# Attention's preparation of three sequences moved into the expert rounds, and the last routing moved up three slots

**Profile.** One profiled execution on the slowest core, in us unless ns is written; L12 is line 12 of the kernel. 1 busy time (PEld: TensorE's weight loads), 2 busy tenths in 40 slices (PEclk: granted clock), 3 DMA queues, 4 the chain that ended last, 5 costly groups with the idle time before them and its releaser, 6 DMA issues.

```text
span 594.4 us, 10516 instructions
## 1 busy us (share of the span) xinstructions
PE 478.3 (80%) x3243; PEld 293.8 (49%) x3243; DVE 403.9 (68%) x1312; ACT 284.1 (48%) x527; POOL 284.1 (48%) x403
## 2 busy tenths in 40 slices
PE   3687878987898999985659989989999648579970
PEld 3654556766643444432423444435455127579970
DVE  4789738998456888875697887888885324424551
ACT  1567696662453444440223676677777322112330
POOL 4210028997302886663640275675845510634661
PEclk9988799999899999996765999999999756959995
DMA  8700000000605343300793023233100120131212
GB/s 355 181 1 1 0 2 2 1 1 1 248 40 132 101 106 105 99 33 1 176 208 43 2 69 96 61 105 83 29 5 3 38 68 6 42 95 46 72 54 71
DMA packets 27789, 41.34 MB, mean 70 GB/s; under 512 B 3372, under 2 KB 19692, under 8 KB 27212
## 3 DMA queue, kind: packets, MB, share of 16 engines
q1 hardware_dynamic: 23576, 31.33, 18.8%
q0 software_dynamic: 4160, 9.35, 5.4%
HBM read 27.98 MB, written 12.48 MB: 68 GB/s over the span
## 4 chain that ended last, share of the span: by engine, by line
PE 50%; DVE 17%; POOL 10%; ACT 7%; issue 7%; DMA 4%; another core or an unknown queue 2%; SPq 0%; DVEq 0%; POOLq 0%; ACTq 0%
PE ps L1739 5%; PE ps L1741 5%; PE ps L1728 5%; PE ps L1843 4%; PE ps L1950 4%; PE ps L1959 3%; PE ps L1757 3%; DVE rows L437 3%; PE ps L1829 3%; PE ps L1566 2%; PE ps L1798 2%; POOL qk_parts L332 2%; DVE st L418 2%; DVE moe L1301 2%
## 5 line engine op out<-in xcount | busy, mean ns | idle before, releaser
L1301 DVE CUSTOM_DVE_ANT_0 moe<-ps,const 128x512 bf16<-128x512 f32 (+3 forms) x256 | 110.6, 486 | 10.0 <-PE ps L1798 9.7
L836 ACT ACTIVATE arena<-ps 128x256 f32<-128x256 f32 (+3 forms) x128 | 86.4, 701 | 44.7 <-PE ps L1829 40.7
L507 POOL TENSOR_TENSOR arena<-arena 128x512 f32<-128x512 f32 x32 | 51.7, 1617 | 54.1 <-DVE arena L1219 53.9
L1798 PE MATMUL ps<-arena 48*128 48x128 bf16 (+3 forms) x256 | 55.7, 328 | 10.7 <-DVE arena L1301 4.7
L1843 PE MATMUL ps<-arena 128*32 128x512 f32 (+3 forms) x512 | 50.9, 471 | 2.2 <-ACT arena L836 1.9
L1829 PE MATMUL ps<-arena 51*128 51x128 bf16 (+3 forms) x256 | 52.5, 313 | 0.0
L1824 PE MATMUL ps<-bconst 64*128 64x64 bf16 x512 | 45.4, 196 | 6.2 <-ACT arena L836 5.1
L635 POOL DMA_INDIRECT tokens_y<-arena,token_at x30 | 29.1, 969 | 44.0 <-DVE arena L1448 39.7
L883 ACT ACTIVATE arena<-ps 128x512 f32<-128x512 f32 x30 | 17.8, 597 | 61.9 <-PE ps L1950 37.8
L1798 PEld LDWEIGHTS ps<-arena 48*128 48x128 bf16 x256 | 16.8, 97 | 55.7 <-DVE arena L1301 31.9
L1950 PE MATMUL ps<-arena 128*128 128x128 f32 x240 | 36.5, 300 | 8.3 <-DVE arena L1435 7.6
(11 more groups left out here) (246 smaller groups left out, 1115.5 us busy)
## 6 DMA issues: line engine op xcount, KB each, us to landing
arena<-expert_weights SPq DMA_DIRECT2D x32, 256.0 KB, 3.4
arena<-moe_in SPq DMA_DIRECT2D x1, 4100.0 KB, 12.5
qk_parts<-arena SPq DMA_DIRECT2D x24, 128.0 KB, 2.4
qk_parts<-arena POOLq DMA_DIRECT2D x24, 128.0 KB, 2.4
arena<-qk_parts POOLq DMA_DIRECT2D x32, 96.0 KB, 2.5
arena<-qk_parts SPq DMA_DIRECT2D x8, 288.0 KB, 6.1
slots_x<-zeros SPq DMA_DIRECT2D x1, 1980.0 KB, 21.4
arena<-slots_x SPq DMA_DIRECT2D x6, 330.0 KB, 4.3
```

Source lines behind the costliest of these rows:

```text
L507: pool.tensor_tensor(yacc[:, ts], yacc[:, ts], pr[:, i % 2, :], ALU.add).then_inc(sem("yacc"), 1)
L836: act.activation(pt[:, u % 4, :, 0:n], ps[:, 4 + 2 * k:6 + 2 * k, 0:n], ACT.Exp, scale=ATT_SCALE).then_inc(sem("probs"), 1)
L1301: v.tensor_tensor_reduce(out=junk[:, done % 2, 0:n], in0=ps[:, k, col:col + n], in1=w["mask"][:, (3 - qt) * P:4 * P], scale=1.0, scalar=3 ...
L1798: mm = pe.matmul(ps[:, k, col:col + n], qaug[lo:lo + KR, b % 2, 2 * g + j // 2, qt * P:(qt + 1) * P], kaug[lo:lo + KR, b % 2, 2 * g + j // ...
```

**Starting point.**

| | us |
|---|---|
| median of the runs | 593.41 |
| lowest, highest run | 590.1, 596.58 |
| profiled execution, its own time | 596.51 |
| its span | 594.4 |
| TensorE busy | 478.3 (80%) |
| VectorE busy | 403.9 (68%) |
| ScalarE, GpSimd busy | 284.1 (48%) each |
| mean granted TensorE clock | 0.887 of full |

**Computes.**

```python
x = x + ga * mamba(norm(x)*(1+ca) + sa)              # layer 0: state space mixer
h = norm(x)*(1+cb) + sb
# layer 0 experts: all 8 are computed for every token, the two best are kept
for e in range(8):
    y += (silu(xs@w1[e].T + b1[e]) @ w2[e].T + b2[e]) * (xs@w3[e].T + b3[e]) * chosen[e]
x = x + gb * (y + shared(h))
# layer 1: attention of 16 heads of width 8, rope, causal
h = norm(x)*(1+ca1) + sa1
q, k, v = rope(h@Wq.T), rope(h@Wk.T), h@Wv.T
x = x + ga1 * (softmax(q@k.T/sqrt(8)) @ v) @ Wo.T
# layer 1 experts: one of 8 per token (hidden width 512), weighted with the softmax of the two best
x = x + gb1 * w_top1 * expert[top1](norm(x)*(1+cb1) + sb1)
```

**Modification.**

- The steps between the rounds and attention, for sequences 0, 1 and 2, go into the rounds of the sequence after them: transpose of the gated sum in round e = 2, of the normed rows in e = 4, and for sequences 0 and 1 the projections in e = 5 and 6 and the values in e = 7. The first group's row maxima (step 0) go into rounds 24 to 31. Sequence 3's residual, norm and transposes go into attention's steps 0 and 1.
- These matmuls use the two PSUM banks that the rounds leave free, in turn.
- The gating goes from VectorE to ScalarE.
- The pieces of q and k are written after the spreads of rounds 18, 20, 21 (sequence 0) and 28, 30, 31 (sequence 1), the reads of sequence 0 after those of 23, 25, 27 and 29.
- Buffers move, so that nothing lies on what the rounds still read; for that the 4100 KB of layer 1's expert weights are loaded in four parts in attention's steps 10 to 13 instead of ahead of the rounds.
- In steps 13 to 15 the router's work of the first half goes some three slots up, and after attention the first two blocks go ahead of the last sequence's router.

```diff
+        PARTS_AFTER = {18: ((0, 0),), 20: ((0, 1),), 21: ((0, 2),), 28: ((1, 0),), 30: ((1, 1),), 31: ((1, 2),)}
...
-        ROUTER_AT = {(13, 7): ("h4T", 0), (14, 1): ("h4T", 1), (14, 4): ("logits", 0), (14, 6): ("ranks", 0)}
+        ROUTER_AT = {(13, 5): ("h4T", 0), (13, 7): ("h4T", 1), (14, 1): ("logits", 0), (14, 4): ("ranks", 0)}
...
             sp.wait_ge(sem("x1"), NT)
-            sp.dma_start(packed["moe1"][:, :], moe1_in).then_inc(sem("ld_moe1"), 16)
...
                     .then_inc(sem(f"spread{i % SPREADS}"), 16)
+                for n, part in PARTS_AFTER.get(i, ()):
+                    parts_out(sp, n, 0, part)
+                    parts_out(sp, n, 1, part)
+                if i == 23:
+                    relayout(sp, "aug_first0", 0, slice(0, 2))
+                elif i in (25, 27, 29):
+                    relayout(sp, "aug0", 0, slice(i - 23, i - 21))
+            relayout(sp, "aug_first1", 1, slice(0, 2))
+            relayout(sp, "aug_first1", 1, slice(2, 8))
...
+                if s in (10, 11, 12, 13):
+                    cs = slice((s - 10) * later // 4, (s - 9) * later // 4)
+                    sp.dma_start(packed["moe1"][:, cs], moe1_in[:, cs]).then_inc(sem("ld_moe1"), 16)
...
             for i in range(32):                                  # GpSimd
                 n, e = divmod(i, E0)
+                if n >= 1 and e == 2:
+                    ln_rstd(pool, 3, n - 1)
+                if 1 <= n < 3 and e in (5, 6):
+                    rotate(2 * (n - 1) + e - 5)
+                if 1 <= n < 3 and e == 7:
+                    rest(2 * (n - 1))
+                if n >= 2 and e == 0:
+                    rest(2 * (n - 2) + 1)
+                if n >= 2 and e in (1, 2):
+                    last_part(2 * (n - 2) + e - 1)
                 pool.wait_ge(sem("pr"), i + 1)
...
+                if n >= 1:                                       # ScalarE, at the end of a round
+                    if e == 1:
+                        gated(n - 1)
+                    if e == 4:
+                        x3_T(n - 1)
+                if 1 <= n < 3 and e == 7:
+                    values(n - 1)
+                    part_hi(n - 1, 0)
+                if n >= 2 and e in (0, 1, 2):
+                    (part_hi, part_mid, part_mid)[e](n - 2, (1, 0, 1)[e])
...
                 if i >= 1:                                       # VectorE
                     product(i - 1)
+                n, e = i // E0 - 1, i % E0
+                if 0 <= n < 3:
+                    if e == 2:
+                        residual(n)
+                    if e == 3:
+                        ln_apply(v, 3, x, xn, n)
+                if 0 <= n < 2 and e in (5, 6):
+                    rope(n, 2 * (e - 5))
+                    rope(n, 2 * (e - 5) + 1)
+                if 24 <= i < 32:
+                    for u in at_slot[i - 24]:
+                        maximum(0, u)
...
                 if i >= 1:                                       # TensorE
                     expert_out(i - 1)
+                n, e = i // E0 - 1, i % E0
+                if n >= 0:
+                    if e == 2:
+                        y0_T(n)
+                    if e == 4:
+                        x3_T(n)
+                if 0 <= n < 2:
+                    if e in (5, 6):
+                        project(n, 2 * (e - 5))
+                        project(n, 2 * (e - 5) + 1)
+                    if e == 7:
+                        project_values(n)
+                if i >= 24:
+                    for u in at_slot[i - 24]:
+                        scores(0, u)
...
-            h4_T(3)                                              # TensorE, after attention
             block_in(0)
             block_in(1)
-            logits(1)
             block_hidden(0)
             block_step(1)
+            h4_T(3)
+            block_step(2)
+            logits(1)
+            block_step(3)
             ranks(1)
```

More of the change, by code:

```diff
@@ L890, in _ @@
                         weighted(it - 1)
-                    if i == 2 and 0 <= it + 1 < 16:
+                    if i == 3 and 0 <= it + 1 < 16:
                         s = it + 1
@@ L913, in _ @@
             attention_T(B - 1)
+            gelu(0)
+            gelu(1)
             h4_T(3)
-            for n in range(0, 6):
+            for n in range(2, 6):
                 gelu(n)
@@ L1324, in attn_out @@
                     .then_inc(sem("x3"), 1)
-            for j in range(4):
-                rope(1, j)
-            ln_apply(v, 3, x, xn, 2)
-            ln_apply(v, 3, x, xn, 3)
             def slot_step(sem_name, n, ins):
@@ new lines, in project_values, with scores @@
+            def project_values(b):
+                k = ring_bank("va", b)
+                for i in range(TPB):
+                    t = TPB * b + i
+                    mm = pe.matmul(ps[:, k, i * P:(i + 1) * P], hT[:, t * P:(t + 1) * P], w["wv"], start=True,
+                                   stop=True)
+                mm.then_inc(sem("ring_ps"), 1)
+            def scores(s, i):
+                b, g = divmod(s, QG)
+                if b >= 2 and i == 0:
+                    pe.wait_ge(sem("aug_group"), 64 * (QG * (b - 2) + g + 1))
+                elif g == 0 and i == 0:
+                    pe.wait_ge(sem(f"aug_first{b}"), 128)
+                elif b == 0 and g == 1 and i == 0:
+                    pe.wait_ge(sem("aug0"), 192)
+                k = ring_bank("mx", s, i)
+                col = 0
+                for qt, j in units[i]:
+                    n = P * (qt + 1)
+                    lo = HALF * (j % 2)
+                    mm = pe.matmul(ps[:, k, col:col + n],
+                                   qaug[lo:lo + KR, b % 2, 2 * g + j // 2, qt * P:(qt + 1) * P],
+                                   kaug[lo:lo + KR, b % 2, 2 * g + j // 2, 0:n], start=True, stop=True)
+                    col += n
+                mm.then_inc(sem("ring_ps"), 1)
@@ new lines, in y0_T, with x3_T @@
+            def y0_T(n):
+                k = ring_bank("y0T", n)
+                pe.wait_ge(sem("y0"), n + 1)
+                for i in range(TPB):
+                    mm = pe.transpose(ps[:, k, i * P:(i + 1) * P], yacc[:, n * S + i * P:n * S + (i + 1) * P], ident)
+                mm.then_inc(sem("ring_ps"), 1)
+            def x3_T(n):
+                k = ring_bank("x3T", n)
+                pe.wait_ge(sem("ln_out"), NT * 2 + TPB * (n + 3))
+                for i in range(TPB):
+                    mm = pe.transpose(ps[:, k, i * P:(i + 1) * P], xn[:, TPB * n + i, :], ident)
+                mm.then_inc(sem("ring_ps"), 1)
```

358 lines of the change are left out of this document (152 added, 206 removed).

**Forecast.** TensorE was taken to bound the rounds without a gap, and a chain the stretch before attention. 596.5 - 42.4 + 22 + 3.5 + 1.3 - 4.5 = 576.4, or 573.3 on the median's scale; forecast 574 us, range 559 to 587.

**After the run.** New time over old: 0.9614, so faster.

The changed kernel takes 569.75 us (median of 10 runs, 568.09 to 574.33), the kernel before beside it 593.08 (10 runs): the ratio is 0.9614, 95% interval 0.9576 to 0.9653, so 23 us faster. The forecast was 574, the range 559 to 587. The profiled execution took 568.15, its span is 565.9 us and its mean granted clock 0.914 (596.51, 594.4 and 0.887 before).

A forecast was written before the change was run, and what follows sets the result against it.

The forecast's parts named there:

- behind the last product: Between the rounds' last product and attention's first transposed scores: 9.3 of 51.7 us stay, so -42.4 us.
- loads in the rounds: Expert rounds: the moved work lengthens them by +22 us, the sum of the longer engine loads; bounds +16.3 and +25.5.
- GpSimd's hold: In the rounds: GpSimd's additions delay VectorE's normed rows, one addition per sequence, 3 x 1.27 = 3.8 us.
- SyncE's queue: Rounds: spreads queued behind the pieces' writes arrive late, 19 by 2.5 us, 22 by about 1; +3.5 us, 0 to 10.
- sequence 3's two transposes: In attention: two transposes of 0.63 us each on a TensorE 90% busy, +1.3 us.
- weights in four parts: The load during attention comes where the transfer engines are nearly idle: 0 us.
- router three slots up: Late attention: only shifts when the scatter runs, 0 us, from -4 to +3.
- blocks 0 and 1 ahead of the router: After attention: the blocks fill TensorE's 6.53 us router wait except about 2 us; -4.5 us, from 0 to -6.5.
- rival of a starved queue: Rounds: nine spreads each 4 us late behind pieces or reads, 36 us more, 606 us in all; chance 0.05.
- the evening out: Rounds: buffers balance longer and shorter loads towards TensorE's own sum, 16.3 us; assumed to cancel 3.8 us of GpSimd delays.
- the rival that the hold eats the gain: Rounds: GpSimd holds VectorE in moved operations and normed rows, 21.7 us on top, 595 us, no change; chance 0.06.
- the rival "more": Rounds at TensorE's sum, no late spread: 564 us; 555 if the tail's 9.45 us wait also goes; chance 0.17.

The follow-up runs named there:

- the fastest version: Changed kernel with sequence 0's pieces two spreads later, first-half router in its old slots, first scatter's parts issued per pair of weighted values: 561.21 us, ratio 0.944.

**Why the prediction came out as it did.**

| term | forecast | measured | from |
|---|---|---|---|
| behind the last product | -42.4 | -44.2 | 51.7 to 7.5 us, the two timelines |
| loads in the rounds | +22 | +22.0 | 24.9 less the 2.9 of the late spreads; GpSimd's hold is in it |
| SyncE's queue | +3.5 | +2.9 | the run with later pieces |
| sequence 3's two transposes | +1.3 | +3 to +5 | attention's opening, 14 traces |
| transpose of the maxima a slot later | none | -4.6 | that part alone on the kernel before |
| weights in four parts | 0 | +2.0 (0.2 to 3.9) | that part alone on the kernel before |
| router three slots up | 0 | +1 to +3 | three pairs of runs |
| blocks 0 and 1 ahead of the router | -4.5 | -5.3 | the run with the old tail |

**Right.** The rounds: 108.40 us (105 to 111 was said), at the full clock, with weighings that wait on spreads at rounds 19 and 22 and at no other but the first ones, longer than worked out (3.51 for 2.5, 1.65 for 1). The eights are 27.35, 31.09 and 30.10 us, where about 28 was said: the second has the late spreads, the third one w2 more and the last product. The gap came out at 7.5 (9 to 10 was said), and block 0's matmuls stand ahead of the last transposes of the router:

```profile
468.52 1.86 PE L1987 MATMUL ps<-arena 128*128 128x128 f32 x7 [2.24 <-DVE arena L1461]
...
472.83 0.60 PE L1914 MATMUL ps<-const,rows 128*128 128x128 f32 x4
```

The rival of a starved queue fell with that: two spreads were late, not nine. (It would have decided from 2.6 us each, not 2.9: its nine spreads stand against 593.4 - 573.3 + 3.5 = 23.6.)

**Wrong: a term that is missing.** "What is removed" follows the way from the maxima to the transposed scores and counts only what lies between the last product and attention. The change also moves the transpose of each step's maxima one slot down, within attention, and the sum has no term for it. It is worth 4.6 us by the runs, 3.3 of them in twelve steps of the trace. Without it the preparation alone, 18.9 us, would be 14.3, and 15.6 was said.

**Wrong: the price of attention's opening.** The prediction put sequence 3's two transposes at their own 1.3 us, "on a TensorE 90% busy", and counted no change for the clock. In the opening TensorE has no free time (14.04 of 14.04 us), and the stretch grew by 4.5 us in the two profiles, by 3 to 5 over all traces. An estimate from the two windows: 14.04 x 0.66 = 9.3 and 18.53 x 0.57 = 10.6 us at the full clock, so about 1.3 is work, as said, and the other 3.2 come with the lower clock and 0.9 us of idle time. This takes back most of what the missing term gives.

**Wrong: the size and the sign of the router's slots.** "The router three slots up only shifts when the scatter runs" misses that TensorE has the router's transposes in front of its scores. The old slots were the faster ones by 0.0044 in ratio against the change, by 0.0055 with the later pieces, and by 0.0021 with the old tail: 1 to 3 us each. The intervals of each pair overlap, so the sign rests on the three together, and the bound of +3 about holds.

**Right in part by luck: GpSimd's hold of VectorE.** It was put at 3.8 us and set against the evening out, without working out either. It costs 2.6 us or more, so the two engines' loads alone come to at most 22.0 - 2.6 = 19.4, where 21.7 was worked out: the two cancel as assumed, but nothing in the prediction shows that they must. The rows held are longer than said (2.91 where 2.4 was the end), so the rival that the hold eats the gain was right in the mechanism and far off in its price of 21.7.

**A row read wrongly, with no effect on the sum.** "Nobody is full there" does not hold for the second window between rounds and attention: VectorE is busy for 19.86 of its 21.00 us.

The median is 4 us below the forecast, and no single term is the reason: the missing term, the gap, the queue and the tail lie 7.8 us below what was said, the opening, the router's slots and the weights 3 to 11 above. That so much cancels is luck. The 3.3 us by which the first round starts earlier are in the two profiled executions, not in the change. The stall of the tail, which the rival "more" needed gone, is still there, as two of 6.71 and 6.65 us.

**What to carry to other kernels.**

- Where a chain of small steps lies between two stages, and the first is bound by one engine, its price inside the rounds can be put at the sum over the rounds of the longer of the two engines' loads: 21.7 here, for 22.0 measured. That it fits to 0.3 us is partly chance, since the measured figure has 2.6 us or more of GpSimd's hold in it.
- A transpose put into a stretch is cheap only where its engine has time left in that stretch. Attention as a whole is 90% full, its opening 100%: 1.3 us of work cost 3 to 5.
- A queue that also feeds the rounds should get only transfers whose data are ready: two spreads late cost 2.9 us, and two spreads' delay of the pieces took it away.
- Every line that a change moves needs a price, also those that look like tidying: the one that moved by a slot was worth a fifth of the gain.

**What the runs showed of the hardware that was not expected.**

Beside a row of indirect DMAs that GpSimd issues 1.26 us apart, ScalarE and VectorE can stand still for 1.9 to 7.6 us at a time in step 15, and for up to 10 in the tail, though in step 15 of the change their inputs had been ready for 3.5 to 6 us and they share nothing with the scatter in the program. With the scatter held back the stalls of step 15 are gone (4 to 7 us of attention). Beside eight parts 1.85 to 2.7 us apart there were none; they came with the row behind them. Such a row need not stop them, as the held-back scatter shows.

Behind the first scatter TensorE's granted clock is 0.50 over 10 us and more in most traces, the kernel before among them, and 0.81 and 0.83 in the fastest version. The length of the stall does not explain it: a longest one of ScalarE of 3.12 us went with the one, of 3.11 us with the other.
